# A four-layer graph network on one core: semaphores raised a stage ahead, rows loaded first, self loops changed inside neighbouring stages

### What is the reference?

```python
def attention(x, mask, W, f1, f2, axis):        # layers 0, 1 (8 heads of 64), layer 2 (4 heads of 128)
    Wh = x @ W                                  # per head
    e = leaky_relu(f1(Wh)[:, None] + f2(Wh)[None, :], 0.2)
    return softmax(where(mask, e, -inf), axis) @ Wh

x = layernorm(x + attention(x, adj > 0, ...))
x = layernorm(x + elu(attention(x, adj > 0, ...)))
x = layernorm(x + elu(attention(x, adj + eye > 0, ...)))      # layer 2: with self loops
s = adj @ x[:, 0]                                             # layer 3: adj as it was given
x = layernorm(x + relu(x @ w_self.T + s[:, None] * w_neigh.sum(1)[None, :]))
```

### What does the change do?

A stage is now a generator. It allocates its semaphores first and hands them out; the GpSimd queue of the stage before it raises them inside its own block. Between two stages there is left the barrier at the end of the block, the clearing and one barrier. In `prepare` the first group of rows is loaded ahead of the weights; VectorE takes the sum and the moments of that group before the score vectors, whose halves stand around the end of the first layer norm, and TensorE turns the first rows before it waits for the score vectors. The two self loop stages are gone: `load_and_prepare` reads the diagonal of adj (4096 single words of 4 bytes) at its end, layer 2's `prepare` adds to each diagonal block of the mask what is missing, and `self_product` takes it off again, by 32 VectorE operations on 128 x 128 blocks in each of them.

```diff
 def start_at_one(nc, sems):
     for s in sems:
         nc.gpsimd.sem_inc(s, ONE)
+
+
+def run(nc, stages):
+
+
+    start_at_one(nc, next(stages[0]))
     nc.all_engine_barrier()
-
-
-def free_semaphores(nc, sems):
-
-    nc.clear_and_free_semaphores(sems)
+    for n, stage in enumerate(stages):
+        following = next(stages[n + 1]) if n + 1 < len(stages) else []
+        for used in (stage.send(following),):
+            nc.clear_and_free_semaphores(used)
     nc.all_engine_barrier()
...
@@ load_and_prepare, SyncE, behind the last group
+            sp.dma_start(edge[:, :], adj.rearrange("i j -> (i j)")[0:N * N:N + 1].rearrange("(c p) -> p c", p=P),
+                         allow_slow_non_contiguous=True).then_inc(edge_loaded, 16)
             sp.wait_ge(f1_stored, ONE + 16 * NG)
...
@@ every stage
         @block.gpsimd
         def _(pool):
+            start_at_one(nc, following)
...
@@ prepare, SyncE
+            load(0, 0)
             for kc in range(KC):
                 dst = w_sb[:, kc, :]
...
-            load(0, 0)
             load(0, 1)
...
@@ prepare, VectorE
-            dve.wait_ge(w_loaded, ONE + 16 * KC)
-            dve.wait_ge(a_loaded, ONE + 32)
-            for k in range(2):
+            def score_vectors(k):
+                if k == 0:
+                    dve.wait_ge(w_loaded, ONE + 16 * KC)
+                    dve.wait_ge(a_loaded, ONE + 32)
                 nc.vector.tensor_tensor(wa_tmp[:, :, :], w_sb[:, :, :],
...
+            def known_loops():
+                dve.wait_ge(edge_loaded, 16)
+                nc.vector.tensor_scalar(more[:, :], edge[:, :], 0.0, None, ALU.is_le).then_inc(loops_known, 1)
+                dve.wait_ge(loops_known, ONE + 1)
+                nc.vector.tensor_scalar(less[:, :], more[:, :], -1.0, None, ALU.mult).then_inc(loops_known, 1)
...
                 values(r, b, 2)
+                if loop_marks is not None:
+                    change_self_loops(nc, 2 * r + b, G, mask, loops, more, loops_added)
                 values(r, b, 3)
 
-            for b in range(2):
-                start_norm(0, b)
-                moments(0, b)
-                finish_norm(0, b)
+            start_norm(0, 0)
+            moments(0, 0)
+            score_vectors(0)
+            finish_norm(0, 0)
+            score_vectors(1)
+            start_norm(0, 1)
+            moments(0, 1)
             f1_rows(0, 0)
+            finish_norm(0, 1)
+            if loop_marks is not None:
+                known_loops()
...
@@ prepare, TensorE
+            turn(0, 0)
             pe.wait_ge(wa_step, ONE + 4)
-            turn(0, 0)
             scores(0, 0)
...
+def change_self_loops(nc, g, G, mask, loops, absent, changed):
+
+
+    for c in range(G):
+        block = mask[:, bass.ds(G // 2 * g + c // 2, 1), bass.ds((G * g + c) * P, P)].rearrange("p o i -> p (o i)")
+        if c % 2:
+            nc.vector.wait_ge(changed, ONE + G * g + c)
+        nc.vector.scalar_tensor_tensor(block, loops[:, (c % 2) * P:(c % 2 + 1) * P], absent[:, bass.ds(G * g + c, 1)], block,
+                                       ALU.mult, ALU.add).then_inc(changed, 1)
...
@@ self_product, VectorE
                 norm.rows(dve, g, x, b)
+                change_self_loops(nc, g, G, mask, loops, less, taken)
                 dve.wait_ge(norm.ready, ONE + G * g + G)
...
@@ gat_kernel
-        own = sb("own", [P, NC // 2, 2 * P], I16)
-        add_self_loops(nc, mask, loops, own)
-        attend(nc, four, 2, mask, v_dram, f1_dram, attn, cols, ident_bf)
-        take_off_self_loops(nc, mask, own)
...
```

More of the change, by code:

```diff
@@ L63, with __init__, buffers @@
 class Norm:
-    def __init__(self, nc, sb, sem, G):
+    def __init__(self, nc, sem, G):
         self.nc, self.G = nc, G
+        self.step = sem("norm_step")
+        self.STEPS = G + 10
+        self.ve_ready, self.ln_done, self.rs0_ready = sem("ve_ready"), sem("ln_done"), sem("rs0_ready")
+        self.ready = sem("x_ready")
+    def buffers(self, sb):
+        G = self.G
         self.stats = sb("stats", [P, G, 6], F32)
@@ L76, in __init__ @@
         self.rs = sb("rs", [P, G], F32)
[L77 to L80, removed]
     def rows(self, dve, g, x, b):
@@ L138, in join_elu, with load_and_prepare @@
     dve.wait_ge(sems["added"], ONE + 2 * g + 2)
-def load_and_prepare(nc, lay, number, x_in, w, a_src, a_dst, v_dram, f1_dram, cols, ident, adj, mask, ident_bf):
+def load_and_prepare(nc, lay, number, x_in, w, a_src, a_dst, v_dram, f1_dram, cols, ident, adj, mask, ident_bf, edge, edge_loaded):
     H, D = lay.H, lay.D
@@ L161, in load_and_prepare, with sem @@
     RAWS = 3
+    sems = []
+    def sem(name):
+        sems.append(nc.alloc_semaphore(f"{name}_{number}"))
+        return sems[-1]
+    adj_loaded = [sem(f"adj_loaded{b}") for b in range(RAWS)]
+    adj_split = [sem(f"adj_split{b}") for b in range(RAWS)]
+    adj_joined = sem("adj_joined")
+    adj_turned = [sem(f"adj_turned{b}") for b in range(2)]
+    adj_kept = [sem(f"adj_kept{b}") for b in range(2)]
+    w_loaded, a_loaded = sem("w_loaded"), sem("a_loaded")
+    wa_step = sem("wa_step")
+    x_loaded, turned = sem("x_loaded"), sem("turned")
+    xT_ready = sem("xT_ready")
+    pR_done, frows_ready, f1_ready, f1_stored = sem("pR_done"), sem("frows_ready"), sem("f1_ready"), sem("f1_stored")
+    pC_done, cols_ready, rho_step = sem("pC_done"), sem("cols_ready"), sem("rho_step")
+    wx_done = sem("wx_done")
+    v_ready = [sem(f"v_ready{c}") for c in range(G)]
+    high_ready = [sem(f"high_ready{b}") for b in range(2)]
+    low_ready = [sem(f"low_ready{b}") for b in range(2)]
+    v_stored = [sem(f"v_stored{b}") for b in range(2)]
+    rem_ready, rho_ready = sem("rem_ready"), sem("rho_ready")
+    k_step, k_turned, k_spread, beta_ready = sem("k_step"), sem("k_turned"), sem("k_spread"), sem("beta_ready")
+    rf_step, rf_ready = sem("rf_step"), sem("rf_ready")
+    following = yield sems
     ctx = ExitStack()
@@ L168, in ps @@
             return ctx.enter_context(nc.psum_tensor(f"{name}_{number}", shape, dt))
[L170 to L174, removed]
         w_sb = sb("w_sb", [P, KC, F], F32)
@@ L209, in load_and_prepare @@
         words = [ps(f"adj_words{b}", [P, QH, P], BF16) for b in range(2)]
[L210 to L229, removed]
         block = ctx.enter_context(nc.Block())
@@ L593, in _, with prepare @@
             nc.tensor.matmul(pC[:, 0, :], kspread[:, :], ident[0:2 * H, 0:2 * H], start=True, stop=True).then_inc(k_spread, 1)
-    free_semaphores(nc, sems)
-def prepare(nc, lay, number, x_in, attn, elu, w, a_src, a_dst, x_out, v_dram, f1_dram, cols, ident):
+    yield sems
+def prepare(nc, lay, number, x_in, attn, elu, w, a_src, a_dst, x_out, v_dram, f1_dram, cols, ident, loop_marks):
     H, D = lay.H, lay.D
@@ L609, in prepare, with sem @@
     LOADS = 16 * (2 if ln else 1)
+    sems = []
+    def sem(name):
+        sems.append(nc.alloc_semaphore(f"{name}_{number}"))
+        return sems[-1]
+    if ln:
+        norm = Norm(nc, sem, G)
+        eluw = {k: sem(f"elu_{k}") for k in ("neg", "exp", "added")}
+        x_ready = norm.ready
+    w_loaded, a_loaded = sem("w_loaded"), sem("a_loaded")
+    wa_step = sem("wa_step")
+    x_loaded = [sem(f"x_loaded{b}") for b in range(2)]
+    x_stored = [sem(f"x_stored{b}") for b in range(2)]
+    turned = [sem(f"turned{b}") for b in range(2)]
+    xT_ready = sem("xT_ready")
+    pR_done, frows_ready, f1_ready, f1_stored = sem("pR_done"), sem("frows_ready"), sem("f1_ready"), sem("f1_stored")
+    pC_done, cols_ready, rho_step = sem("pC_done"), sem("cols_ready"), sem("rho_step")
+    wx_done = sem("wx_done")
+    v_ready = [sem(f"v_ready{c}") for c in range(G)]
+    high_ready = [sem(f"high_ready{b}") for b in range(2)]
+    low_ready = [sem(f"low_ready{b}") for b in range(2)]
+    v_stored = [sem(f"v_stored{b}") for b in range(2)]
+    rem_ready, rho_ready = sem("rem_ready"), sem("rho_ready")
+    k_step, k_turned, k_spread, beta_ready = sem("k_step"), sem("k_turned"), sem("k_spread"), sem("beta_ready")
+    rf_step, rf_ready = sem("rf_step"), sem("rf_ready")
+    loops_added, loops_known = sem("loops_added"), sem("loops_known")
+    following = yield sems
+    if loop_marks is not None:
+        mask, loops, edge, more, less, edge_loaded = loop_marks
     ctx = ExitStack()
@@ L616, in ps @@
             return ctx.enter_context(nc.psum_tensor(f"{name}_{number}", shape, dt))
[L618 to L622, removed]
         w_sb = sb("w_sb", [P, KC, F], F32)
@@ L630, in prepare @@
             neg = wa_tmp
-            norm = Norm(nc, sb, sem, G)
-            eluw = {k: sem(f"elu_{k}") for k in ("neg", "exp", "added")}
-            x_ready = norm.ready
+            norm.buffers(sb)
         xT = sb("xT", [P, 2, G, KC, P], F32)
@@ L658, in prepare @@
         pC = ps("pC", [P, G, P], F32)[:, :, 0:2 * H]
[L660 to L676, removed]
         block = ctx.enter_context(nc.Block())
@@ L1059, in attend, with sem @@
     HALF = U // 2
+    sems = []
+    def sem(name):
```

(167 more changed lines are left out.)

### What did one profiled run look like?

The page is one execution under the profiler, slowest core; times in us unless marked ns, Lnnn a source line. Parts: engine busy times, 40 slices in busy tenths (PEclk is TensorE's granted clock), DMA queues, the critical chain, the costliest instruction groups (busy, mean ns, idle before and its releaser), DMA issues. The chain is left out here.

```text
span 4522.2 us, 201719 instructions
## 1 busy us (share of the span) xinstructions
PE 3903.5 (86%) x85794; PEld 3513.9 (78%) x85794; DVE 3684.6 (81%) x5589; ACT 2955.0 (65%) x2084; POOL 234.6 (5%) x104
## 2 busy tenths in 40 slices
PE   6869999999997778999999999586999999998680
PEld 3449999999997338999999999334999999998350
DVE  7879999999997868999999999795666666666657
ACT  3568889888886438888988888343555555554421
POOL 1310000000000230000000000042000000000000
PEclk9989999999998899999999999798999999999775
DMA  8964344444442644444444443453232232321625
GB/s 323 371 226 153 146 153 157 163 151 148 154 156 108 236 163 155 155 153 156 151 150 155 160 153 135 148 192 136 81 109 88 87 109 83 119 84 63 228 95 216
DMA packets 375364, 697.17 MB, mean 154 GB/s; under 512 B 92000, under 2 KB 190304, under 8 KB 363008
## 3 DMA queue, kind: packets, MB, share of 16 engines
q1 hardware_dynamic: 371072, 688.01, 41.9%
q10 hardware_dynamic: 4224, 8.39, 0.5%
HBM read 242.35 MB, written 118.42 MB: 80 GB/s over the span
## 5 line engine op out<-in xcount | busy, mean ns | idle before, releaser
L1178 ACT ACTIVATE y<-f1b,f 128x2048 int8<-128x2048 f32 (+1 forms) x1536 | 2546.1, 1713 | 799.7 <-DVE T L1217 739.3
L1312 PE MATMUL acc<-val,S 128*128 x40960 | 1832.0, 202 | 41.8 <-DVE S L1214 16.6
L1312 PE MATMUL acc<-val,T 128*128 x40960 | 1788.5, 201 | 0.0
L1312 PEld LDWEIGHTS acc<-val,S 128*128 128x128 bf16 x40960 | 1660.0, 99 | 65.9 <-issue 57.7
L1312 PEld LDWEIGHTS acc<-val,T 128*128 128x128 bf16 x40960 | 1629.0, 99 | 0.0
L1207 DVE TENSOR_TENSOR y<-y,mask 128x1024 int32<-128x1024 int32 (+1 forms) x768 | 800.1, 1042 | 61.0 <-ACT y L1178 36.6
L1214 DVE TENSOR_SCALAR S<-w,beta 128x2048 bf16<-128x2048 int16 (+1 forms) x768 | 508.7, 662 | 174.2 <-PE acc L1312 162.0
L1217 DVE TENSOR_SCALAR T<-w,beta 128x2048 bf16<-128x2048 int16 (+1 forms) x768 | 509.5, 663 | 124.3 <-PE acc L1312 93.6
L1217 DVE TENSOR_SCALAR T<-y,beta 128x2048 bf16<-128x2048 int16 (+1 forms) x768 | 507.2, 660 | 103.7 <-PE acc L1312 103.6
L1214 DVE TENSOR_SCALAR S<-y,beta 128x2048 bf16<-128x2048 int16 (+1 forms) x768 | 506.5, 659 | 4.2 <-PE acc L1312 4.0
L975 POOL TENSOR_TENSOR vh<-vf,vh 128x1040 f16<-128x1040 f32 (+1 forms) x64 | 156.2, 2451 | 2669.3 <-ACT vh L934 2669.3
(11 more groups left out here) (186 smaller groups left out, 1867.1 us busy)
## 6 DMA issues: line engine op xcount, KB each, us to landing
w<-y SPq DMA_DIRECT2D x512, 512.0 KB, 2.9
adj_raw<-in_adj SPq DMA_DIRECT2D x64, 1024.0 KB, 8.1
w<-y SPq DMA_DIRECT2D x256, 256.0 KB, 2.3
values<-vh SPq DMA_DIRECT2D x64, 520.0 KB, 2.9
val<-values SPq DMA_DIRECT2D x64, 520.0 KB, 4.5
f1b<-f_rows SPq DMA_DIRECT2D x32, 1024.0 KB, 5.0
attended<-part SPq DMA_DIRECT2D x48, 512.0 KB, 4.8
values<-vh SPq DMA_DIRECT2D x32, 516.0 KB, 2.7
```

Of the source, the lines that this page charges most:

```text
L1178: nc.scalar.activation(sign_byte[k][:, 1 - byte, :], f1b[s][:, 0, :], ACT.Sign, bias=f12[:, U * jq + 2 * k + byte, bass.ds(H + h, 1)]).the ...
L1312: last = nc.tensor.matmul(acc[:, c // CPB, at:at + D1], M[u % 2][:, c * P:(c + 1) * P], val[:, U * jq + u, v0:v0 + D1], start=False, stop= ...
```

### How long did it take before?

| what | value |
|---|---|
| time, median of 3 runs | 4524.88 us (4517.48 to 4531.09) |
| profiled execution: time, span | 4523.98 us, 4522.2 us |
| TensorE matmul busy, share of the span | 3903.5 us, 86% |
| VectorE | 3684.6 us, 81% |
| ScalarE | 2955.0 us, 65% |
| GpSimd | 234.6 us, 5% |
| mean granted TensorE clock | 0.916 of full speed |
| layer 1's prepare, 1505 to 1675 us: TensorE, VectorE busy | 159.59 and 139.31 of 170.00 us |
| layer 2's prepare, 2912 to 3095 us: TensorE, VectorE busy | 164.12 and 161.14 of 183.00 us |
| self_product, 4220 to 4360 us: TensorE, VectorE busy | 125.76 and 78.61 of 140.00 us |

### What did the forecast say?

The attentions take most of the time, their inner loops unchanged; the change acts at idle borders and two prepares' starts. Savings 16 + 10 + 6 + 10, less 3, 1 and 2, make 36 us: 4489 us, range 4476 to 4503.

### Did it help?

Change in run time: -0.74%.

The changed kernel took 4489.15 us (median of four runs; 4488.36 to 4494.38) beside 4523.24 us before (median of four runs): a ratio of 0.9926, 95% interval 0.9909 to 0.9943, or 34 us less. Its profiled execution has a span of 4486.8 us, 35.4 us under the span of before.

A forecast was written before the change was run, and what follows sets the result against it.

The forecast's parts named there:

- Borders: Between stages, where every engine is idle: a raised semaphore costs about 0.08 us, a border without raises some 1.2 us.
- the plain ones: Borders at the first two attentions, about 3 us each, two prepares, 4 each, last two stages, 2 in all: 16 us saved.
- the two with a self loop stage in them: Borders around layer 2's attention: 11.5 us becomes one border, saving 10; 5.9 us goes with part of the barriers, saving 6.
- Rows first in prepare: Start of two prepares: with rows loaded before weights, scores start about 5 us sooner in each, 10 us saved.
- Self loop operations: 32 small VectorE operations of about 0.2 us, 6 us: 3 lost in layer 2's prepare, 1 in self_product, mostly hidden.
- The diagonal's load: Load of 4096 pieces, about 8 to 10 us, partly in front of the first attention's loads: 2 us lost.
- The strongest way to a slower time: Slow 4-byte pieces hold the first attention's loads back 35 us or more, VectorE's added work exposed: about 4530 us; slower 0.02.

### Why the forecast of the time was right, and two of its steps were not

The forecast was 4489 us, the time 4489.15 us. The main cause of the gain is the borders between stages: the eight of them took 54.5 us before and 16.4 us after, 38.2 us less, more than the whole gain of 34 us. The rest is a loss and smaller gains, most of which the forecast had at other sizes or not at all.

**Borders, right in mechanism, somewhat short in size.** The forecast read a price of 0.08 us for each semaphore that GpSimd raises while all engines wait, by comparing a border with 2 raises and one with 39. Raising each semaphore twice added 0.081 us for each raise at the borders, and the kernel took 28.5 us more. The forecast left 1.2 us for a border without raises: it took the raises off a border of the old kind and nothing for its barriers. But both barriers outside the block are gone from a border, as the one that the new code still calls stands behind the last stage. 0.26 us was measured between the last operation of a prepare and the first load of the attention behind it. With the new borders alone, the old order in prepare and the two small stages kept, the kernel took 4491.36 us against 4518.82 us for the kernel before in the same comparison, 27.5 us less. The forecast had 32 us for all borders, 16 for the plain ones, 10 and 6 for the two with a self loop stage in them. The gain was 38.2 us: 20.4, 11.1 and 6.7.

**Rows first in prepare, 10 us forecast, 4 us found: this step failed.** The forecast took the start of the first score products, about 5 us sooner, for the gain of the whole stage. Those products did begin 4.8 us sooner in layer 1. But with the old order put back, layer 1's prepare took 219.25 us beside 219.07 us, and layer 2's 258.19 beside 254.42 us: 0.2 and 3.8 us. The first is nothing, as four profiles with the old order gave 218.4 to 219.4 us for layer 1's prepare and two with the new one 219.1. The second is known to about 2 us, as stages of the same code differed by up to 2.4 us. The second group's scores in layer 1 began 46.9 and 46.8 us after the start of the stage, so the lead was gone after one of the stage's 8 groups of rows.

VectorE has nearly the same work up to the end of the second group's norm in either order, so only its waits can shrink. In layer 1 they were 7.86 us for the first load and twice 1.79 us for the inverse roots from ScalarE, 11.4 us, in the kernel before; in the changed one 8.23 us for the first load and 2.27 us for ScalarE's copy of the scores, 10.5 us. The normalisation of the second group's rows began 35.1 us after the start instead of 36.2 (35.7 with the old order put back). In layer 2 the waits before were 9.05, twice 1.79 and 1.67 us (for an exponential), 14.3 us, and after 8.12 and 2.27 us, 10.4 us; the second group's rows began at 42.0 instead of 45.6 us (46.1 with the old order put back), 3.6 to 4.1 us sooner, about what the stage won. Reordering fills waits; it takes no work away.

In layer 1 that last microsecond went too. There the new order has TensorE wait 2.38 us for the second half of the score vectors, and 2.78 us for ScalarE, whose queue has the second group's inverse root in front of the copy of the scores and waits for VectorE's moments with it. The eight score matmuls between took 5.30 us at a granted clock of 0.68, where they took 3.61 us at 1.00 with the old order put back. But the kernel before, with the old order as well, ran the same eight in 6.01 us at 0.59. So the order alone does not set this clock, and what did stays open.

**Self loop operations, 3 us forecast, 13.4 us found: this step failed.** The forecast priced one operation on a 128 x 128 block at 0.2 us, 6 us in all, and took half of it as hidden. Without these operations layer 2's prepare took 241.07 us instead of 254.42. Two readings were wrong. The stage's VectorE was not near its limit but at it in the middle groups. This is a part of one group of the changed kernel, VectorE's operations and one of GpSimd, by start and duration:

```profile
2936.68 0.33 DVE L1372 SCALAR_TENSOR_TENSOR mask<-loops,more,mask 128x128 int16 x1
2937.35 0.67 DVE L1372 SCALAR_TENSOR_TENSOR mask<-loops,more,mask 128x128 int16 x2 [0.35 <-DVE mask L1372]
2937.99 2.08 POOL L1007 TENSOR_TENSOR vh<-vf,vh 128x1032 f16<-128x1032 f32 x1 [4.81 <-ACT vh L965]
2938.28 1.94 DVE L1372 SCALAR_TENSOR_TENSOR mask<-loops,more,mask 128x128 int16 x1 [0.26 <-DVE mask L1372]
2940.15 0.16 DVE L850 COPY vf<-rho 128x8 f32<-128x8 f32 x1
2940.22 1.27 DVE L854 TENSOR_TENSOR vf<-pW,rho 128x512 f32<-128x512 f32 x2
```

In this whole group VectorE has no gap over 0.15 us but those that the new operations make themselves, so their time is the stage's time. And four of them take 3.47 us here (2936.68 to 2940.15), not 0.8: 0.33 us where nothing disturbs one, two gaps of 0.35 and 0.26 us where one waits for the one ahead of it, and 1.94 us for the one that runs into GpSimd. The last is not all new cost. The kernel before paid it elsewhere in the group, with a tiny operation (timeline of the kernel before, the first line being two operations of GpSimd):

```profile
2959.67 7.36 POOL L975 TENSOR_TENSOR vh<-vf,vh 128x1032 f16<-128x1032 f32 x2 [4.81 <-ACT vh L934]
2962.95 2.05 DVE L811 TENSOR_SCALAR shifted<-f 128x16 f32 x1
2964.93 0.15 DVE L812 TENSOR_SCALAR shifted<-f 128x16 f32 x1
2965.00 2.05 DVE L813 TENSOR_SCALAR f2low<-f 128x16 f32 x1
```

The last of these takes 2.05 us here, and in the changed kernel's group 0.16 us, since GpSimd's work of that group now collides with a self loop operation instead. So a group became longer by 3.47 less 1.89, about 1.6 us; measured from one group to the next it is 27.3 us where it was 25.6, and eight groups at these 1.7 us make 13.6. In self_product, where VectorE was busy for 78.61 of 140 us, the same 32 operations cost nothing: 171.2 and 171.1 us with and without them. The forecast had 1 us there.

**The diagonal's load, 2 us forecast, nothing found.** It landed in 5.0 us, where 8 to 10 us were estimated, and before the attention issued its first load. (The estimate's base, 4.8 us for a store in 256-byte pieces, is the median of 48 stores of which 16 have 512-byte pieces; those in 256-byte pieces took 4.9 us.) The strongest way to a slower time rested on this load and did not come.

**The sum.** By the parts, 38.2 us of borders and 4.0 us of order, less 13.4 us of self loop operations, make 28.8 us, where 34 us were timed and the profile shows 35.4. The forecast had no term for what fills this: the attentions, whose code did not change, took 8.1 us less in the profile, 4.9 of it in layer 2's, while the two prepares came out 1.4 us longer than the parts say. In layer 2's attention the granted clock was 0.97 instead of 0.96 of full speed and TensorE, which bounds that stage, was busy for 984.12 instead of 988.62 us. The three attentions summed to 3385.0 to 3387.6 us in the three profiles without the small stages and to 3391.0 to 3393.1 us in the three with them. No row shows why, and one profile of each kernel can't tell it from chance; it stays open. That the total came out within a microsecond of the forecast is luck: 6 us more at the borders, 8 us in the attentions and 2 us for the diagonal's load made up for 6 us less from the order and 9 us more for the self loop operations.

### What carries over to other kernels?

Count what an engine does alone while the others stand at a barrier: here 261 semaphore raises at 0.08 us, two barriers at each border and two small stages were 38 us, 0.8% of the kernel. The raises and the barriers show only as idle time of all engines. Work put first in a stage pays only as far as it fills a wait that the stage's later work depends on: here 4.8 us at the first group's scores were 0.1 us at the second's. Compare the second group, not the first. Before small work is moved into a neighbouring stage, look whether its engine has gaps there: the same 32 operations cost 13.4 us in the stage whose VectorE had none and nothing in the one that was busy for 56% of the time.

### What did the runs show of the hardware?

- A tiny VectorE operation (128 x 16, 0.15 us) that meets a running GpSimd operation which reads and writes on-chip memory takes 1.9 to 2.1 us, about the length of the GpSimd operation (2.08 us). The Trainium skill, SBUF — State Buffer (section SBUF: two separate sides), describes a port pair that VectorE (in some modes, or with two on-chip inputs) and GpSimd take in turn for a whole instruction, by a lock and not by sharing; the trace agrees, as the stalled operation took about GpSimd's length whether it was 128 x 16 (2.05 us, alone 0.15) or 128 x 128 with two on-chip inputs (1.94 us, alone 0.33).
- Such a stall moves rather than adds: with four more operations in a group it fell on one of them and left another.
- Raising a semaphore from GpSimd cost 0.081 us for each one, over 261 of them, with nothing else running.
- 4096 pieces of 4 bytes, each from another row of a 64 MB array, landed in 5.0 us.
